# A recommendation tower in float32: four of layer 0's 17 tiles per chunk as three rounded passes, products written over their loaded rows, rest parts made by GpSimd

## The edit

In items 0, 3, 5 and 7 of a chunk the first tile is multiplied in three rounded passes. VectorE copies the product to `zh` (`float32r`), GpSimd makes `zl = z - zh`, and there is one buffer of each. ScalarE and VectorE make the two parts of those four weight tiles once, during chunk 0. VectorE now writes the products over the rows in `xs`, the buffer `z` is gone, and SyncE loads a slot when TensorE has used it (`z_used`) and not when the product is made (`z_ready`). The layer 0 items that TensorE runs during chunk 0 and the half items before it stay in full precision. The hidden layers at the end lie in `g_sb` instead of `z`.

```diff
+SPLIT_ITEMS = (0, 3, 5, 7)
+SPLIT_TILES = tuple(T0 - 1 if r == 0 else QT * (r - 1) for r in SPLIT_ITEMS)
+SPLITS = len(SPLIT_ITEMS)
+FIRST_FOLD_AFTER = {3: (1,), 7: (2,), 11: ((1, 0), 3)}
+FOLD_AFTER = {0: ((0, 3),), 3: (0, (0, 5)), 7: (1, (0, 7)), 11: (2, (1, 0)), 15: (3,)}
...
-        z = sb("z", [P, ZRING, QT, NC])
+        zh = sb("zh", [P, NC], F32R)
+        zl = sb("zl", [P, NC], F32R)
+        w0h = sb("w0h", [P, SPLITS, H], F32R)
+        w0l = sb("w0l", [P, SPLITS, H], F32R)
...
                 for r in items:
-                    sp.wait_ge(z_ready, at(g, c, ITEMS, r - ZRING + 1 + EXTRA))
+                    sp.wait_ge(z_used, at(g, c, ITEMS, r - ZRING + 1 + EXTRA))
                     load_xs(s, r)
...
                     if k >= ZRING:
-                        sp.wait_ge(z_ready, k - ZRING + 1)
+                        sp.wait_ge(z_used, k - ZRING + 1)
...
+            def make_zl(g, c, r):
+
+                pool.wait_ge(zh_ready, split_count(g, c, r))
+                nc.gpsimd.tensor_tensor(zl[:], xs[:, r % ZRING, 0, :], zh[:].bitcast(F32), ALU.subtract)\
+                    .then_inc(zl_ready, 1)
...
                         .then_inc(gathered_first if first and j < HALF_GATHERS else gathered[s], 16)
-                    if j in fold_after:
-                        fold(fold_after[j])
+                    for q in fold_after.get(j, ()):
+                        fold(q)
...
-                           fold_after={3: 1, 7: 2, 11: 3} if k == 0 else {3: 0, 7: 1, 11: 2, 15: 3},
-                           fold=lambda q: fold(g, c, q))
+                           fold_after=FIRST_FOLD_AFTER if k == 0 else FOLD_AFTER,
+                           fold=lambda q: fold(g, c, q) if isinstance(q, int) else make_zl(g, c + q[0], q[1]))
...
+                    if k == 0 and j == FIRST_X1_AFTER:
+                        act.wait_ge(w0_ready, 1)
+                        nc.scalar.activation(w0h[:], split_w0, ACT.Copy).then_inc(w0h_ready, 1)
...
                 dve.wait_ge(xs_loaded[r % ZRING], at(g, c, 32 * per, 32 * (per + r // ZRING + 1 + extra)))
-                dve.wait_ge(z_used, at(g, c, ITEMS, ITEMS + r - ZRING + 1 + EXTRA))
                 tiles = len(item_tiles(r))
-                nc.vector.tensor_tensor(z[:, r % ZRING, 0:tiles, :],
+                nc.vector.tensor_tensor(xs[:, r % ZRING, 0:tiles, :],
                                         xi[:, par, :].unsqueeze(1).to_broadcast([P, tiles, NC]),
                                         xs[:, r % ZRING, 0:tiles, :], ALU.mult).then_inc(z_ready, 1)
+                if split and r in SPLIT_ITEMS:
+
+                    used = max([s + 1 for s in SPLIT_ITEMS if s < r], default=max(SPLIT_ITEMS) + 1 - ITEMS)
+                    dve.wait_ge(z_used, at(g, c, ITEMS, ITEMS + used + EXTRA))
+                    dve.wait_ge(z_ready, at(g, c, ITEMS, ITEMS + r + 1 + EXTRA))
+                    nc.vector.tensor_copy(zh[:], xs[:, r % ZRING, 0, :]).then_inc(zh_ready, 1)
...
-                for n, t in enumerate(tiles):
-                    mm = nc.tensor.matmul(acc0[:], w0_sb[:, t, :], z[:, r % ZRING, n, :],
-                                          start=(r == 0), stop=(r == ITEMS - 1 and n == len(tiles) - 1))
+                if split and r in SPLIT_ITEMS:
+                    t = tiles.pop(0)
+                    i = SPLIT_TILES[1:].index(t) if r else SPLITS - 1
+                    pe.wait_ge(zh_ready, split_count(g, c, r))
+                    nc.tensor.matmul(acc0[:], w0h[:, i, :], zh[:], start=(r == 0), stop=False)
+                    nc.tensor.matmul(acc0[:], w0l[:, i, :], zh[:], start=False, stop=False)
+                    pe.wait_ge(zl_ready, split_count(g, c, r))
+                    mm = nc.tensor.matmul(acc0[:], w0h[:, i, :], zl[:], start=False, stop=False)
+                for t in tiles:
+                    n = t - tiles[-1] + len(item_tiles(r)) - 1
+                    mm = nc.tensor.matmul(acc0[:], w0_sb[:, t, :], xs[:, r % ZRING, n, :],
+                                          start=(r == 0), stop=(t == QT * (ITEMS - 1) - 1))
                 mm.then_inc(z_used, 1)
...
+                        if k == 1 and item_after[u] == 0:
+                            pe.wait_ge(w0l_ready, 1)
+                        use_item(g, c, item_after[u], k != 0)
```

More of the change, by code:

```diff
@@ L177, in cin_tower @@
         ids_sb = acc[:, 0, 0:NCHUNK * GATHERS // H, :].rearrange("p n h -> p (n h)").bitcast(I32)
+        split_w0 = w0_sb[:, SPLIT_TILES[1]:T0:SPLIT_TILES[2] - SPLIT_TILES[1], :]
         w1_raw = g_sb[:, 0:FIELDS, :]
@@ L186, in cin_tower @@
         wt1d_sb = xi[0:DENSE, 0, :]
-        zflat = z[:].rearrange("p a b n -> p (a b) n")
-        h1_sb = zflat[:, 0:M1, :]
-        h2_sb = zflat[:, M1:M1 + M2, :]
+        gflat = g_sb[:].rearrange("p f b -> p (f b)")[:, 0:(M1 + M2) * BATCH].rearrange("p (m b) -> p m b", b=BATCH)
+        h1_sb = gflat[:, 0:M1, :]
+        h2_sb = gflat[:, M1:M1 + M2, :]
         y_sb = acc[0:1, 0, 0:BATCH // H, :].rearrange("p n h -> p (n h)")
@@ L240, in cin_tower @@
         z_used = sem("z_used")
+        zh_ready = sem("zh_ready")
+        zl_ready = sem("zl_ready")
+        w0h_ready = sem("w0h_ready")
+        w0l_ready = sem("w0l_ready")
         x1_ready = sem("x1_ready")
@@ L284, in cin_tower, with split_count @@
         xs_half = xs[:].rearrange("p a b n -> p a (b n)").rearrange("p a (t n) -> p a t n", n=HALF)
-        z_half = z[:].rearrange("p a b n -> p a (b n)").rearrange("p a (t n) -> p a t n", n=HALF)
+        def split_count(g, c, r):
+            return at(g, c, SPLITS, SPLIT_ITEMS.index(r) + 1 - SPLITS)
         def slot_gathers(s, uses):
@@ L379, in _ @@
             run_chunks(sp, chunk)
-            sp.wait_ge(z_ready, ITEMS * NCHUNK + EXTRA)
+            sp.wait_ge(z_used, ITEMS * NCHUNK + EXTRA)
             sp.dma_start(wt1_sb, wt1[0:3 * H, :].rearrange("(k p) m -> p k m", p=H)).then_inc(top_loaded, 16)
@@ L428, in _ @@
             pool.wait_ge(b1_loaded, 16)
-            gather(2, 3, 2, fold_after={7: 0}, fold=lambda q: fold(0, 0, q))
+            gather(2, 3, 2, fold_after={7: (0,)}, fold=lambda q: fold(0, 0, q))
             def chunk(g, c, k):
@@ L437, in chunk @@
                     gather(GC * g + c + AHEAD, GC * g + c + AHEAD + 1, s,
-                           fold_after={3: 1, 7: 2, 11: 3} if k == 0 else {3: 0, 7: 1, 11: 2, 15: 3},
-                           fold=lambda q: fold(g, c, q))
-                else:
-                    for q in range(NQ):
-                        fold(g, c, q)
+                           fold_after=FIRST_FOLD_AFTER if k == 0 else FOLD_AFTER,
+                           fold=lambda q: fold(g, c, q) if isinstance(q, int) else make_zl(g, c + q[0], q[1]))
+                else:
+                    for after in FOLD_AFTER.values():
+                        for q in after:
+                            if isinstance(q, int):
+                                fold(g, c, q)
+                            elif k + 1 + q[0] < NCHUNK:
+                                make_zl(g, c + q[0], q[1])
             run_chunks(pool, chunk)
@@ L612, in make_half_item @@
                 dve.wait_ge(xs_loaded[s], 32 * (HALF_RING[:k].count(s) + 1))
-                if k >= ZRING:
-                    dve.wait_ge(z_used, k - ZRING + 1)
                 tiles = len(half_tiles(k))
                 m = k // HALF_ITEMS
-                nc.vector.tensor_tensor(z_half[:, s, 0:tiles, :],
+                nc.vector.tensor_tensor(xs_half[:, s, 0:tiles, :],
                                         xi[:, 0, m * HALF:(m + 1) * HALF].unsqueeze(1).to_broadcast([P, tiles, HALF]),
@@ L630, in split_half_x1, with make_item @@
                                         AX_X, ALU.add).then_inc(summed, 1)
-            def make_item(g, c, r):
+            def make_item(g, c, r, split=True):
                 par = (c + 1) % 2
@@ L719, in chunk @@
                         for r in FIRST_MAKE_ITEM_AFTER.get(j, ()):
-                            make_item(g, c + r // ITEMS, r % ITEMS)
+                            make_item(g, c + r // ITEMS, r % ITEMS, split=r >= ITEMS)
+                    if k == 0 and j == BATCHES - 1:
+                        dve.wait_ge(w0h_ready, 1)
+                        nc.vector.tensor_tensor(w0l[:], split_w0, w0h[:].bitcast(F32), ALU.subtract)\
+                            .then_inc(w0l_ready, 1)
                     if k != 0 and j in MAKE_ITEM_AFTER:
@@ L765, in _, with use_item @@
             pe.wait_ge(w0_ready, 1)
-            def use_item(g, c, r):
+            def use_item(g, c, r, split):
                 pe.wait_ge(z_ready, at(g, c, ITEMS, ITEMS + r + 1 + EXTRA))
                 tiles = item_tiles(r)
-                for n, t in enumerate(tiles):
-                    mm = nc.tensor.matmul(acc0[:], w0_sb[:, t, :], z[:, r % ZRING, n, :],
-                                          start=(r == 0), stop=(r == ITEMS - 1 and n == len(tiles) - 1))
+                if split and r in SPLIT_ITEMS:
```

(7 more changed lines are left out.)

## The program it belongs to

```python
e = jnp.stack([tbl_f[ids[:, f]] for f in range(64)], axis=1)      # [512, 64, 16]
x_vec = e
for W, b in ((W0, b0), (W1, b1), (W2, b2)):                       # 128 outputs each
    z = jnp.einsum('bhd,bfd->bhfd', x_vec, e).reshape(B, h * f, d)
    x_vec = jnp.einsum('oc,bcd->bod', W, z) + b[None, :, None]
    outs.append(x_vec.sum(axis=2))
h = jnp.concatenate([jnp.concatenate(outs, axis=1), dense_ctx], axis=1)
y = relu(relu(h @ W_top1 + b_top1) @ W_top2 + b_top2) @ W_top3
```

## Baseline

| | |
|---|---|
| median of three runs | 1139.37 us |
| the profiled execution: its time, its span | 1141.91 us, 1140.1 us |
| TensorE busy (PE) | 1098.9 us, 96% |
| ScalarE busy (ACT) | 904.8 us, 79% |
| VectorE busy (DVE) | 855.8 us, 75% |
| GpSimd busy (POOL) | 683.7 us, 60% |
| granted TensorE clock, mean | 0.996 |

### Profiler output for the unedited kernel

One profiled execution on the slowest core, in us unless ns is written; L12 is line 12 of the kernel. 1 busy time (PEld: TensorE's weight loads), 2 busy tenths in 40 slices (PEclk: granted clock), 3 DMA queues, 4 the chain that ended last, 5 costly groups with the idle time before them and its releaser, 6 DMA issues. The chain is left out here.

```text
span 1140.1 us, 17525 instructions
## 1 busy us (share of the span) xinstructions
PE 1098.9 (96%) x4518; PEld 767.0 (67%) x4518; DVE 855.8 (75%) x1508; ACT 904.8 (79%) x3242; POOL 683.7 (60%) x612
## 2 busy tenths in 40 slices
PE   1899999999999999999999999999999999999999
PEld 0675576676767767666667867666676876666746
DVE  3596989788885678888786577888787577878950
ACT  1586788888986689898988589888888678889942
POOL 7888988876675447768584365858676422333320
PEclk9999999999999999999999999999999999999989
DMA  6736333324334333333334523333343523312020
GB/s 224 196 93 154 96 89 80 90 70 102 99 101 125 101 86 77 86 78 89 89 102 108 141 76 87 76 86 77 86 113 85 164 61 84 83 29 86 1 110 1
DMA packets 53496, 107.82 MB, mean 95 GB/s; under 512 B 11505, under 2 KB 25201, under 8 KB 52498
## 3 DMA queue, kind: packets, MB, share of 16 engines
q1 hardware_dynamic: 36994, 87.71, 28.9%
q10 hardware_dynamic: 8208, 16.86, 4.7%
q0 software_dynamic: 8192, 2.11, 2.0%
HBM read 102.44 MB, written 4.20 MB: 94 GB/s over the span
## 5 line engine op out<-in xcount | busy, mean ns | idle before, releaser
L532 ACT ACTIVATE batch_sb<-y_act_ps,x0t_sb 128x128 f32<-128x128 f32 x3040 | 814.9, 437 | 145.6 <-PE y_act_ps L869 140.4
L416 POOL TENSOR_TENSOR acc<-acc 128x768 f32<-128x768 f32 (+2 forms) x192 | 247.1, 1287 | 332.6 <-DVE acc L736 290.8
L709 DVE SCALAR_TENSOR_TENSOR batch_sb<-y_dve_ps,x0t_sb,batch_sb 128x128 f32<-128x128 f32 x1024 | 286.9, 342 | 193.7 <-PE y_dve_ps L869 188.4
L402 POOL DMA_INDIRECT xg<-in_table,rows_chunk x256 | 337.8, 1319 | 71.2 <-issue 64.1
L865 PE MATMUL y_act_ps<-w1h,x1h 128*128 128x512 f32 x768 | 350.2, 456 | 7.4 <-DVE x1l L651 3.4
L869 PE MATMUL y_act_ps<-w1h,x1l 128*128 128x512 f32 x768 | 301.7, 393 | 0.0
L867 PE MATMUL y_act_ps<-w1l,x1h 128*128 128x512 f32 x768 | 300.4, 391 | 0.0
L772 PE MATMUL acc<-z,w_sb 128*128 128x512 f32 x510 | 241.5, 593 | 1.9 <-DVE z L642 1.9
L736 DVE TENSOR_TENSOR acc<-acc,batch_sb 128x1536 f32<-128x1536 f32 x120 | 213.4, 1778 | 7.4 <-ACT batch_sb L532 0.6
L865 PEld LDWEIGHTS y_act_ps<-w1h,x1h 128*128 128x128 f32 x768 | 144.5, 188 | 77.4 <-ACT batch_sb L532 27.6
L867 PEld LDWEIGHTS y_act_ps<-w1l,x1h 128*128 128x128 f32 x768 | 144.8, 189 | 47.7 <-issue 24.0
(11 more groups left out here) (82 smaller groups left out, 628.4 us busy)
## 6 DMA issues: line engine op xcount, KB each, us to landing
xs<-x_scratch SPq DMA_DIRECT2D x256, 256.0 KB, 3.9
w_sb<-in_w ACTq DMA_DIRECT2D x52, 256.0 KB, 3.9
g_sb<-in_w SPq DMA_DIRECT2D x2, 2048.0 KB, 11.3
xg<-in_table,rows_chunk POOLq DMA_INDIRECT x256, 5.5
x_scratch<-xg SPq DMA_DIRECT2D x64, 64.0 KB
xi<-x_scratch SPq DMA_DIRECT2D x30, 128.0 KB, 2.8
xs<-x_scratch SPq DMA_DIRECT2D x30, 128.0 KB, 2.8
batch_sb<-in_w ACTq DMA_DIRECT2D x3, 1024.0 KB, 6.9
```

Of the source, the lines that this page charges most:

```text
L402: nc.gpsimd.indirect_dma_start(out=xg[:, s, j * DIM:(j + 1) * DIM], out_offset=None, in_=table, in_offset=bass.IndirectOffsetOnAxis(ap=row ...
L416: nc.gpsimd.tensor_tensor(acc[:, par, 0:width, :], acc[:, par, 0:width, :], acc[:, par, width:2 * width, :], ALU.add).then_inc(folded, 1)
L532: last = nc.scalar.activation(batch_sb[:, b, i, n * H:(n + 1) * H], y_act_ps[i][:, n * H:(n + 1) * H], ACT.Copy, scale=scale_of(par, q, f))
L709: last = nc.vector.scalar_tensor_tensor(out=slot, in0=y_dve_ps[j % 2][:, n * H:(n + 1) * H], scalar=scale_of(par, q, f), in1=slot, op0=ALU ...
```

## A guess before measuring

The prediction took TensorE to set the end, its matmuls running almost back to back. Its terms, 9.6 - 1.5 - 2.5 - 1.5 = 4.1 us less, gave 1135.3 us; it predicted 1135 us, range 1127 to 1148.

## Timing with the edit

The kernel now needs 2.1% more time.

The changed kernel takes 1159.16 us (median of four runs, 1157.05 to 1165.36) where the kernel before took 1137.28 in its four (1135.01 to 1139.53): a ratio of 1.0208, 95% interval 1.0162 to 1.0254. It is slower by 2%, where a small gain was forecast, and lies outside the range. The profiled execution before took 1141.91 us, more than any of those four, so the two profiled spans (1140.1 and 1155.4 us) lie closer together than the medians.

What follows compares the result with a forecast made beforehand.

Steps and rivals of the forecast that it cites:

- thin place: GpSimd's making of zl at items 3 and 7: 1.7 us to spare at item 3, ready about 554.9 at item 7.
- The allowance of 1.5 us: TensorE's waits for late zl, behind GpSimd's gather or fold: 1.5 us lost in all.
- The gain, 9.6 us: TensorE's split tiles: three rounded passes 0.17 us shorter than a full-precision tile, over 56 tiles 9.6 us saved.
- ScalarE, 1.5 us off: TensorE's weight loads, waiting 27.6 us for ScalarE's scaling: shorter items move toward that wait, 1.5 us of gain lost.
- Loads released later, 2.5 us: Row loads wait for TensorE's use of the slot: room in steady chunks, 2.5 us lost in half items at the start.
- The strongest way to the other side: zl 0.7 us late at items 3 and 7 in 14 chunks: 19.6 us, about 1151; slower by over 0.5% had 0.24.

## Looking back

### Why the prediction was wrong

**The main cause.** The rest part `zl` was put into the queue of GpSimd, behind folds (GpSimd's additions of partial sums) and gathers, and TensorE, which sets the end, waited for it. At item 7 it waited in 10 of the 14 chunks, and the way to item 8 grew by 18.3 us in all, with the lower clock behind some of the waits. At the first split tile the way grew by 4.9 us, there together with a wait for `w0l`, the rest parts of the split weight tiles. With `zl` made by VectorE, and nothing else changed, the kernel went from 2.1% slower than before to even with it (ratio 0.999, interval 0.9966 to 1.0014). That run changes the queue and the length of the instruction at once (1.29 to 0.69 us in the median). The 0.6 us less are not enough for waits of about 2 us, and with `zl` of item 7 only moved ahead of the fold, still on GpSimd, the waits at item 7 were gone too.

**The step that failed.** The prediction found the right thin place and mis-sized its term: it allowed 1.5 us in all for late `zl`. It had `zl` of item 7 ready at 554.9 us and TensorE there at 554 to 556, from the times of the old profile. There TensorE in fact starts the item at 556.29 and would have asked for `zl` 0.46 us later, which leaves 1.85 us of room. But in the middle of the changed kernel's profile (item 7 at 569.45) the fold ahead of that `zl` started 1.88 us later against TensorE than in the old profile (5.53 us ahead of the item and not 7.41) and took 2.27 us longer (6.80 and not 4.53): 4.15 us lost where 1.85 were to spare, and TensorE waited 1.92. The allowance of 1.5 us was one sum for a kernel that repeats such a chunk about every 63 us, and here ten of 14 chunks were short. The term measured 23.2 us, from the two profiles with `zl` on GpSimd and on VectorE: 20.2 at item 7, 1.0 at item 3 of two chunks and 2.0 around the first split tile. Their spans are 1155.4 and 1132.1 us.

**Why the fold was later and longer.** It is not the work of `zl` on GpSimd alone: with `zl` on VectorE the fold still took 5.39 us or more in all 14 chunks. Nor is it the writing over the loaded rows: with that alone the fold of an ordinary chunk started 7.4 us ahead and took 4.5, as before. What is left is VectorE's new work, which stands ahead of the addition that releases the fold and moves its instructions against GpSimd's; how much each does was not measured. The stretching itself shows in the rows. The last step of the fold, an addition of 128 columns, took 0.47 us in the old profile and 1.85 in the middle of the new one; it started 0.48 us behind VectorE's addition of two operands and ended 0.31 us behind it (570.72 and 570.41). The step ahead of it took 1.33 us, started 0.35 us behind VectorE's multiplication and ended 0.33 us behind it. The other way, VectorE's multiplications of 1024 columns went from 1.32 us on the mean to 1.63 with `zl` on GpSimd, and to 1.42 with `zl` on VectorE. The Trainium skill, "SBUF — State Buffer", section "SBUF: two separate sides", says that a GpSimd instruction that reads SBUF and a VectorE instruction with two SBUF inputs exclude each other: the one that starts first holds a shared port pair for the whole instruction, and the other blocks. These rows agree. What this blocking costs alone no run measured.

**Could it have been ordered better?** With `zl` of item 7 ahead of the fold the waits there vanished, and the kernel took 1149.8 us (ratio 1.0115): about half of the loss was left. GpSimd then waited 53.3 us for `zh`, and `zl` was late at items 0 and 3. With `zl` of item 0 moved as well it took 1153.2 us (1.0168), no better. Two orders were tried, not all.

**The gain, 9.6 us: right.** Three rounded passes were forecast 0.17 us shorter than a full-precision tile; with `zl` by VectorE, where no pass waits for it, the distances between items are 0.17 to 0.23 us shorter, mostly 0.18, which over 56 tiles is 10 us. In the total it shows once nothing waits: with `zl` by VectorE and the weights' parts made in batches 3 and 4 of chunk 0 the kernel took 1128.29 us, ratio 0.9914 (0.9884 to 0.9945), with the cost at the start still inside. Against 1138.26 for the kernel before on that chip this is 9.8 us, by the interval 6.3 to 13.2; that it falls so close to 9.6 is luck.

**ScalarE, 1.5 us off: not seen.** TensorE's weight loads waited for it 27.6 us before, 27.1 in the changed kernel, and 28.0 and 25.5 in the two kernels with `zl` by VectorE, where the shorter items arrived in full.

**Loads released later, 2.5 us, in the half items alone: right.** The products written over their rows, with no tile split, cost 0.22% (0.03 to 0.41), 2.5 us, and no ordinary chunk in the middle changed. That the number is the same is partly luck, as the interval is 0.3 to 4.7 us. In the changed kernel's profile 3.4 us stand at that place.

**Not in the prediction at all: w0l.** The rest parts of the four weight tiles are made at the end of chunk 0, and TensorE waited 4.15 us for them. In the changed kernel this costs little: with these parts made early alone it took 1155.75 us (1.0177, an interval that overlaps), since `zl` was later still. Without the queue on GpSimd it costs about 5 us (spans of 1132.1 and 1127.2 us).

**The strongest way to the other side** was named as `zl` 0.7 us late at items 3 and 7 in all 14 chunks, 19.6 us, for about 1151 us; the prediction's own terms add up to 1153.4 with it. The mechanism was this one. It came at item 7 with waits of 1.5 to 2.3 us in seven chunks and 0.2 in three, and at item 3 with 0.23 and 0.25 us in two. That the total of 23.2 us lies near those 19.6 is luck: neither the number of waits nor the length of one was right.

### What to carry to other kernels

When an operand of the engine that sets the end is moved to another engine's in-order queue, the margin has to hold against everything that stands ahead of it there, timed as it will run beside the new work, not as in the old profile. A margin that is lost in one turn of a loop is likely to be lost in most (here in ten of 14, in seven of them by 1.5 us or more), so a small allowance is the wrong form: price it by the turn, times the number of turns. If the data are ready while that queue idles or works on other things, make the operand on the engine that already has them: here 0.69 us on VectorE undid what 1.3 us in GpSimd's queue had cost.

### What the runs showed of the hardware

Stretched instructions of GpSimd end a fixed time behind VectorE's two-operand instruction, by their own kind. A step of 128 columns, 0.46 us alone, took 1.3 to 1.9 us and ended 0.30 to 0.33 us behind it, in the kernel before as well as after. `zl`, 1.29 us alone, ended 1.14 to 1.17 us behind it in nine of the ten cases in which it took over 1.8. Both are the instruction's own length less about 0.15 us, as if nearly all of its work were done after VectorE's. An example is `zl` of item 7 in chunk 1 of the changed kernel, with VectorE at the same time:

```profile
169.35 2.33 POOL L414 TENSOR_TENSOR zl<-xs,zh 128x512 fp32r<-128x512 f32 x1
```

```profile
169.32 1.22 DVE L668 TENSOR_TENSOR xs<-xi,xs 128x1024 f32<-128x1024 f32 x1
170.45 2.85 DVE L772 TENSOR_TENSOR acc<-batch_sb 128x1536 f32<-128x1536 f32 x1
```

`zl` ends at 171.68, 1.14 us behind the multiplication (170.54); the addition behind that takes 2.85 us where most of its kind take 1.75, and ends 1.62 us behind `zl`. The mean busy time of both engines is thus no price of the work alone. `zl` over 512 columns takes GpSimd 1.29 us in the median (1.26 to 2.82) and VectorE 0.69 (0.69 to 0.84), a ratio of 1.9; the Trainium skill, "GPSIMD Engine Reference", section "3.1 Elementwise — side-by-side cycle accounting", has 1.96 for an addition of 2048 float32 columns, and this case, a subtraction of 512, comes close to it.

Behind some waits of TensorE of about 2 us and more its clock fell to the lower of its two levels, 1.2 GHz. After the 4.15 and 2.54 us in chunk 1 the passes started 0.43 us apart instead of 0.23, from 126.5 to about 131, and the granted clock of that stretch is 0.50; the windows of the changed kernel show it in the wider stretch, and after it the stretches of item 7 in chunks 2 and 3 (columns: busy time and count of PE, PEld, DVE, ACT and POOL, then granted clock, DMA share, GB/s):

```profile
90.00:120.00 30.00, 26.91 (x91) 16.33 (x89) 24.34 (x35) 19.56 (x71) 26.67 (x23) 1.00 0.58 151
120.00:150.00 30.00, 25.32 (x86) 17.63 (x87) 19.97 (x33) 17.06 (x64) 24.41 (x22) 0.83 0.31 75
...
236.00:245.00 9.00, 7.90 (x26) 5.71 (x27) 5.27 (x9) 4.26 (x18) 6.19 (x5) 0.81 0.25 63
...
300.00:309.00 9.00, 7.06 (x30) 5.10 (x29) 6.81 (x13) 6.11 (x26) 7.93 (x6) 1.00 0.27 62
```

In chunk 2 TensorE had waited 2.31 us and the clock fell; in chunk 3 it had waited 1.94 and the clock stayed. The length alone does not decide: after 1.92 us in chunk 11 it fell, after 2.32 in chunk 10 it stayed. The distance from item 7 to item 8 grew by 2.0 to 2.4 us where it stayed and by 3.6 and 3.9 in the two where it fell. A wait can cost nearly twice what its row says; which ones do was not settled.
